# A rewritten order for the last FFN blocks and the first step of the second attention

## The edit

It takes the steps beyond the last block out of the FFN's loop and writes them out by hand, in another order on each engine. The split of the first output weights moves into this part; for it they get the place that the later W_base split had, and that gets tiles of its own. A single Exp is placed there as well. Query unit 4 moves out of step 0 of the attention: its matmuls stand before the first scores, its sine product ahead of step 0, its cosine product and rotation between the maxima and the reciprocal of step 0. The first V split of VectorE moves from after step 0 to before it.

```diff
+        wo_hi0 = split1[:, 0, :].rearrange("p (h n) -> p h n", h=R)
+        wo_lo0 = split1[:, 1, :].rearrange("p (h n) -> p h n", h=R)
...
-                UNITS_AT = {B: (0, 1), B + 1: (2,), B + 2: (3,)}
...
@@ GpSimd, FFN
+                    inner_back(B - 1)
+                    sin_part(pool, 0)
+                    ln_root(pool, 1)
+                    wo_first_lo(0)
+                    wo_first_lo(1)
+                    sin_part(pool, 1)
+                    wo_first_lo(2)
+                    ln_root(pool, 1)
+                    sin_part(pool, 2)
+                    wo_first_lo(3)
+                    sin_part(pool, 3)
@@ VectorE, FFN
+                    inner_round(B - 1)
+                    cos_part(dve, 0, b_u[0])
+                    residual(B - 2)
+                    rotate(dve, 0, 0, 0)
+                    cos_part(dve, 1, b_u[1])
+                    rotate(dve, 1, 0, 1)
+                    residual(B - 1)
+                    for u in (2, 3):
+                        cos_part(dve, u, b_u[u])
+                        rotate(dve, u, 0, u)
@@ ScalarE, FFN
+                    output_lo(B - 4)
+                    act.wait_ge(s_wofirst, 16 * R)
+                    for h in range(R):
+                        act.activation(wo_hi0[:, h, :], wo_first[h], ACT.Copy).then_inc(s_wohi, 1)
+                    swap(act, 0, b_u[0])
+                    output_norm(B - 3)
+                    output_hi(B - 3)
+                    inner_from_psum(B - 1)
+                    output_norm(B - 2)
+                    swap(act, 1, b_u[1])
+                    output_lo(B - 3)
+                    act.activation(exp_first[:, :], neg_half[:, :], ACT.Exp)
+                    output_hi(B - 2)
+                    output_norm(B - 1)
+                    swap(act, 2, b_u[2])
+                    output_lo(B - 2)
+                    swap(act, 3, b_u[3])
+                    output_hi(B - 1)
                     output_lo(B - 1)
@@ TensorE, FFN
+                    output_rest(B - 4)
+                    queries_first(0)
+                    down(B - 2)
+                    transpose_output(B - 3)
+                    transpose_inner(B - 1)
+                    queries_first(1)
+                    output_rest(B - 3)
+                    down(B - 1)
+                    transpose_output(B - 2)
+                    queries_first(2)
+                    output_rest(B - 2)
+                    queries_first(3)
+                    transpose_output(B - 1)
                     output_rest(B - 1)
@@ attention stage
-            wb_hi = split1[:, 0, :].rearrange("p (c n) -> p c n", c=C)
-            wb_lo = split1[:, 1, :].rearrange("p (c n) -> p c n", c=C)
+            wb_hi = alloc(st, "wb_hi", [P, C, D], F32R)
+            wb_lo = alloc(st, "wb_lo", [P, C, D], F32R)
...
-                ahead = (4, 5) if isinstance(k, int) and j == 0 and not last else (j + 5,)
...
+            UNIT_4 = (4, b_q[0], 1, 0, 1)
...
-                run_steps(pool, step, split_first)
+                sin_part(pool, UNIT_4[0])
+                run_steps(pool, step)
...
-                run_steps(act, step, split_first)
+                swap(act, UNIT_4[0], UNIT_4[1])
+                run_steps(act, step)
...
                     if with_scores(j, last):
                         mask_and_max(n, j % 2, j % 8)
+                    if j == 0:
+                        u, src, half, h, _w = UNIT_4
+                        cos_part(dve, u, src)
+                        rotate(dve, u, half, h)
...
-                run_steps(dve, step, v_first)
+                v_first()
+                run_steps(dve, step)
...
+                queries(pe, *UNIT_4)
                 run_steps(pe, step)
```

More of the change, by code:

```diff
@@ L108, in build @@
         s_qmm, s_qswap, s_qt1, s_qt2, s_qrot = (sem(n) for n in ("s_qmm", "s_qswap", "s_qt1", "s_qt2", "s_qrot"))
+        s_wohi, s_wolo = sem("s_wohi"), sem("s_wolo")
+        wo_hi0 = split1[:, 0, :].rearrange("p (h n) -> p h n", h=R)
+        wo_lo0 = split1[:, 1, :].rearrange("p (h n) -> p h n", h=R)
         def by_seq(ap):
@@ L826, in build @@
                 is_ = alloc(st, "is_", [P, 3, NBI], F32)
+                exp_first = alloc(st, "exp_first", [P, 1], F32)
                 i_8 = alloc(st, "i_8", [P, INTER], FP8)
@@ L843, in build @@
                 b_u = [gu[0][0], gu[0][1], gu[1][0], gu[1][1]]
-                UNITS_AT = {B: (0, 1), B + 1: (2,), B + 2: (3,)}
-                def units_at(s):
-                    return UNITS_AT.get(s, ())
                 def output_norms(b):
@@ L878, in inner_back, with wo_first_lo @@
                                            ALU.mult).then_inc(s_iq, 1)
[L880 to L883, removed]
+                    def wo_first_lo(h):
+                        pool.wait_ge(s_wohi, h + 1)
+                        pool.tensor_tensor(wo_lo0[:, h, :], wo_first[h], wo_hi0[:, h, :].bitcast(F32), ALU.subtract)\
+                            .then_inc(s_wolo, 1)
+                    for s in range(B):
+                        if s >= 1:
                             inner_back(s - 1)
@@ L889, in _ @@
                             ln_root(pool, 0)
[L890 to L894, removed]
-                            ln_root(pool, 1)
+                        inner_units(s)
+                        if s >= 2:
+                            ln_root(pool, 1)
+                    inner_back(B - 1)
[9 more added lines that the diff above has]
+                    sin_part(pool, 3)
                 @blk.vector
@@ L910, in inner_round, with residual @@
                                           saturate=False).then_inc(s_i8, 1)
[L912 to L915, removed]
+                    def residual(b):
+                        dve.wait_ge(s_dn, b + 1)
+                        dve.scalar_tensor_tensor(x_res[:, b, :], bd[:, :], tg[:, 2:3], x_res[:, b, :],
+                                                 ALU.mult, ALU.add).then_inc(s_res1, 1)
+                        dve.wait_ge(s_res1, b + 1)
+                        ln_stats(dve, x_res[:, b, :], 1)
+                    for s in range(B):
+                        if s >= 1:
                             inner_round(s - 1)
@@ L918, in _ @@
                             input_scale(dve, input_max(dve, s + 1))
-                        if s < B:
-                            gate_up(s, 0)
+                        gate_up(s, 0)
                         if s + 2 < B:
                             ln_stats(dve, x_res[:, s + 2, :], 0)
-                        if s < B:
-                            gate_up(s, 1)
+                        gate_up(s, 1)
                         if s + 1 < B:
                             input_round(dve, s + 1)
[L927 to L941, removed]
-                            wq_split_lo(dve, s - B + R, s - B + R)
@@ L943, in _ @@
[L943 to L946, removed]
+                        gate_up(s, 2)
+                        dve.wait_ge(s_mul, 3 * s + 3)
+                        need(dve, s_iq, s)
+                        link(dve, dve.tensor_reduce(is_[:, 0, :], to_blocks(inter[:, :]), AX_X, ALU.max,
+                                                    apply_absolute_value=True))
@@ new lines, in _ @@
+                        exponent_scale(dve, is_).then_inc(s_isc, 1)
+                        if s >= 2:
+                            residual(s - 2)
+                        if s >= B - R:
+                            wq_split_lo(dve, s - B + R, s - B + R)
+                    inner_round(B - 1)
[4 more added lines that the diff above has]
+                    rotate(dve, 1, 0, 1)
@@ L973, in output_lo, with output_norm, output_hi @@
                         act.activation(xT_lo[:, :, b * P:(b + 1) * P], by_chunk(bn2[:, :]), ACT.Copy).then_inc(s_n2lo, 1)
+                    def output_norm(b):
+                        need(act, s_n2T, b)
+                        ln_apply(act, x_res[:, b, :], xn2[:, :], 1)
+                    def output_hi(b):
+                        act.wait_ge(s_n2T, b + 1)
+                        act.activation(xT_hi[:, :, b * P:(b + 1) * P], by_chunk(bn2[:, :]), ACT.Copy).then_inc(s_n2hi, 1)
                     x_from_psum(0)
-                    for s in range(B + 3):
-                        if s < B:
-                            silu(s, 0)
+                    for s in range(B):
+                        silu(s, 0)
                         if s >= 4:
@@ L981, in _ @@
                         if s >= 3:
[L982 to L989, removed]
+                            output_norm(s - 3)
+                        silu(s, 1)
+                        silu(s, 2)
+                        if s >= 1:
                             inner_from_psum(s - 1)
@@ L994, in _ @@
                             x_from_psum(s + 1)
-                        if B - R <= s < B:
+                        if s >= B - R:
                             wq_split_hi(act, s - B + R, s - B + R)
                         if s >= 3:
[L998 to L1002, removed]
```

(51 more changed lines are left out.)

## The computation

```python
# B=8 sequences of S=128 tokens, D=512; P=128 partitions
x = x + tanh(g_xattn[0]) * L0_xattn(ctx, ctx, layernorm(x))
x = x + tanh(g_ffn[0])   * L0_ffn(layernorm(x))      # see below
x = x + tanh(g_xattn[1]) * L1_xattn(layernorm(x), ctx, ctx, mask)
x = x + tanh(g_ffn[1])   * L1_ffn(layernorm(x))      # base + sparsemax-routed LoRA

def L0_ffn(x):                       # 512 -> 1376 -> 512, weights quantised to 4 bits,
    inter = silu(mx(x) @ mx(w_gate).T) * (mx(x) @ mx(w_up).T)   # activations to 6 bits,
    return mx(inter) @ mx(w_down).T                              # blocks of 32

def L1_xattn(q, k, v, mask):         # 32 query heads, 8 key/value heads, head size 128
    q, k = rope(q @ wq), rope(k @ wk)                # v @ wv; 4 query heads per kv head
    w = softmax(where(mask, q k.T / sqrt(128), -1e9))
    return concat(w @ v) @ wo
```

## Baseline

| | before |
|---|---|
| time, median of 3 runs | 856.89 us (855.12 to 858.15) |
| profiled execution: its time, its span | 855.91 us, 854.1 us |
| busy: PE, DVE, ACT, POOL | 762.6, 636.6, 465.0, 331.2 us |
| PE busy and granted clock, 300 to 312 us | 8.88 of 12 us, 1.00 |
| PE busy and granted clock, 312 to 325 us | 12.30 of 13 us, 0.87 |
| PE busy and granted clock, 325 to 333 us | 3.18 of 8 us, 0.63 |
| PE busy and granted clock, 340 to 348 us | 8.00 of 8 us, 1.00 |

### Profiler output for the unedited kernel

How to read it: one execution, slowest core, us unless ns; L and a number is a source line. 1 busy time by engine, 2 the same in 40 slices (tenths; PEclk the granted TensorE clock), 3 DMA queues, 4 the chain that set the end, 5 groups by cost and what they waited for, 6 DMA issues and landing times.

```text
span 854.1 us, 12573 instructions
## 1 busy us (share of the span) xinstructions
PE 762.6 (89%) x3904; PEld 604.8 (71%) x3912; DVE 636.6 (75%) x1202; ACT 465.0 (54%) x1168; POOL 331.2 (39%) x298
## 2 busy tenths in 40 slices
PE   2799988666668887999999999999999999998998
PEld 2577866542334566888888888888888888887875
DVE  4489999937887637778777777777877778768755
ACT  3656645433343566665665656656656566655520
POOL 2356666325675535322333223332233322334320
PEclk9699998969997998999999999999999999999999
DMA  8633342133000020301213102103103102200002
GB/s 294 218 124 111 122 136 93 74 120 126 1 2 0 1 75 9 115 25 58 67 26 87 44 18 86 49 13 88 48 13 111 37 1 62 50 0 1 1 2 99
DMA packets 52246, 55.71 MB, mean 65 GB/s; under 512 B 7576, under 2 KB 33304, under 8 KB 52192
## 3 DMA queue, kind: packets, MB, share of 16 engines
q1 hardware_dynamic: 52192, 55.09, 20.4%
HBM read 44.59 MB, written 10.49 MB: 64 GB/s over the span
## 4 chain that ended last, share of the span: by engine, by line
PE 59%; DVE 2%; ACT 1%; issue 1%; POOL 1%; POOLq 0%; ACTq 0%; DVEq 0%
PE c_o L181 7%; PE c_o L180 7%; PE c_q L179 7%; PE c_o L179 7%; PE c_q L181 7%; PE c_q L180 7%; PE c_s L1551 6%; PE c_pt L1558 3%; PE c_ot L179 2%; PE c_ot L181 2%; PE c_ot L180 2%; PE c_o L1679 0%; DVE stats L209 0%; DVE x_res L1419 0%; PE c_q L1632 0%
## 5 line engine op out<-in xcount | busy, mean ns | idle before, releaser
L1259 POOL TENSOR_TENSOR pn<-pr,rinv 128x512 f32<-128x512 f32 x64 | 66.6, 1041 | 327.2 <-DVE rinv L1400 327.2
L1305 ACT ACTIVATE pr<-sc_m,nmax 128x128 f32<-128x128 f32 x256 | 99.7, 391 | 80.1 <-DVE nmax L1395 80.1
L179 PE MATMUL c_o<-wo_hi,oT_hi 128*128 128x512 f32 x256 | 101.5, 396 | 2.1 <-DVE oT_lo L1414 2.1
L181 PE MATMUL c_o<-wo_hi,oT_lo 128*128 128x512 f32 x256 | 101.7, 397 | 0.0
L180 PE MATMUL c_o<-wo_lo,oT_hi 128*128 128x512 f32 x256 | 101.2, 395 | 0.0
L179 PE MATMUL c_q<-xT_hi,split 128*128 128x512 f32 x240 | 100.9, 421 | 0.0
L181 PE MATMUL c_q<-xT_hi,split 128*128 128x512 f32 x240 | 95.3, 397 | 0.0
L180 PE MATMUL c_q<-xT_lo,split 128*128 128x512 f32 x240 | 94.5, 394 | 0.0
L151 DVE TENSOR_TENSOR r_cos<-c_q,tab 128x512 f32<-128x512 f32 x60 | 41.5, 691 | 63.4 <-ACT r_swap L141 63.4
L146 POOL TENSOR_TENSOR r_sin<-r_swap,tab 128x512 f32<-128x512 f32 x64 | 82.6, 1291 | 10.2 <-ACT r_swap L141 9.2
L1323 ACT ACTIVATE oT_hi<-c_ot 128x512 fp32r<-128x512 f32 x64 | 38.3, 599 | 87.9 <-PE c_ot L181 87.8
(11 more groups left out here) (284 smaller groups left out, 1953.0 us busy)
## 6 DMA issues: line engine op xcount, KB each, us to landing
raw<-in_L_xattn_wq_dram SPq DMA_DIRECT2D x32, 256.0 KB, 4.3
wo_raw<-in_L_xattn_wo_dram SPq DMA_DIRECT2D x28, 256.0 KB, 2.7
kt_scratch<-k_rot SPq DMA_DIRECT2D x16, 256.0 KB, 2.1
v_scratch<-v_out SPq DMA_DIRECT2D x16, 256.0 KB, 2.5
raw<-kt_scratch SPq DMA_DIRECT2D x8, 512.0 KB, 3.6
raw<-v_scratch SPq DMA_DIRECT2D x8, 512.0 KB, 5.0
raw<-in_L_ffn_w_down_dram SPq DMA_DIRECT2D x8, 344.0 KB, 3.8
raw<-in_L_ffn_w_gate_dram SPq DMA_DIRECT2D x10, 256.0 KB, 4.0
```

The lines of the kernel that those rows point to most:

```text
L179: pe.matmul(out_ap, lhs[0], rhs[0], start=start, stop=False)
L181: return pe.matmul(out_ap, lhs[1], rhs[0], start=False, stop=stop)
L1259: pool.tensor_tensor(pn[:, :, :], pr[:, :, :], rinv[:, :].unsqueeze(2).broadcast_to([P, R, S]), ALU.mult).then_inc(s_nrm, 1)
L1305: last = act.activation(pr[:, h, :], sc_m[:, h, :], ACT.Exp, bias=nmax[:, 1, h:h + 1], scale=L1_SCALE, accum_out=rsum[:, h:h + 1])
```

## Measured

Run time stayed within half a per cent, down by 0.41%.

The changed kernel takes 853.12 us (median of 8 runs, 852.49 to 853.27); the kernel before, run beside it, 856.35 us (median of 8). The ratio is 0.9959 with a 95% interval of 0.9949 to 0.997, that is 2.6 to 4.4 us less. The profiled execution took 852.49 us with a span of 850.7 us, 3.4 us less than the span before.

The account below looks back on a forecast made before the run. From step 3 of the second attention on, TensorE was taken to bound the kernel, so gains ahead of it reach the end. 856.9 - 7 (wait and clock) + 1 (short softmax cover) = 850.9 us, range 847.8 to 854.2 us.

Parts of the forecast that it names:

- All three of its terms: 7 us removed before step 3, about 1 us given back in the softmax cover, the FFN tail's end about unchanged.
- the 6.01 us of GpSimd's subtractions between steps 0 and 1 hold up VectorE and so TensorE: Attention step 1: GpSimd's 6.01 us of subtractions delay VectorE, so TensorE stands 5.1 us before the first weighing of V.
- wait and clock together give 7 us: Attention steps 1 and 2: the 5.1 us TensorE wait and about 2 us of lower clock both go, 7 us.
- the shorter cover for the softmax costs 1 us: Attention step 0: one query unit, about 2.7 us, covers a 4.8 us softmax instead of two; TensorE about 1 us short.
- the tail, with the split moved into it, ends where it did: FFN tail: the stage ends near where it was, at 311.5 to 312 us.
- the sum of its series: End of the FFN tail: last normalisation, swaps 2 and 3, sines, one more subtraction, last rotation, ending at 311.5 to 312 us.
- The way to the other side: FFN tail and softmax cover: subtractions hold up residuals and rotations by 6 us, short cover costs 2 us more; 858.5 us.

## Review

### Why the prediction was right, and where it missed

The main cause of the measured outcome is that TensorE no longer stands before the first weighing of V and no longer starts at half speed after it. That stretch, from the last query matmul ahead of it to the scores of step 3, took 15.62 us before and 10.08 us after, 5.54 us less, with a wait of 0.7 us instead of 5.1 us. The wait fell because GpSimd's subtractions no longer lengthen three operations of VectorE ahead of it (2.9 us) and because VectorE's V split no longer stands among them. With the split of the first output weights alone moved out, the stretch took 11.56 us (4.1 us less than before), with everything but that move 12.80 us (2.8 us less), with the V split alone moved ahead 14.79 us (0.8 us less). So the split is the larger part when it is moved first, and half when it is moved last. Of the 5.5 us 2.2 us were given back ahead of the wait: 0.6 us in the FFN's tail, 1.6 us at the start of the attention. What remains, 3.3 us, agrees with the measured 3.2 us (856.35 to 853.12 us).

The forecast was 850.9 us, 6 us less; about half of that came, inside the range. All three of its terms were off, and in the same direction, so no two errors cancelled.

- **That the 6.01 us of GpSimd's subtractions between steps 0 and 1 hold up VectorE and so TensorE: right.** Three operations of VectorE that ran beside them lost 2.9 us to them, and the wait fell by just that, 5.1 to 2.2 us, when they alone went. The rest of the fall is the V split, which no longer stands in the chain (5.1 to 3.3 us by itself, of which 0.8 us is its length undisturbed), and TensorE coming 1.2 us later for lack of probabilities. The forecast took the wait for the work of one culprit.
- **That wait and clock together give 7 us: too much by 0.9.** Without the new wait in it the stretch gave 6.1 us. A wait of 0.7 us stayed. The clock's part came, the scores of step 2 taking 1.05 us instead of 1.91, but with its neighbours it gave about 1.7 us and not 2: from the first weighing of V to the second matmul of the next query unit it took 4.29 us before and 2.59 us after, the new wait left out. The forecast also set the timeline's 1.91 us beside 0.89 us of the chain; the timeline's own length at full speed is 1.05 us.
- **That the shorter cover for the softmax costs 1 us: too little by 1.2.** The wait of step 0's transposes came as forecast, 1.2 us; a second one of 0.6 us in step 1 was not in the sum, nor 0.5 us of lower clock at the start of the stage, which was down from the first matmul, where before the first scores still took 1.13 us. That last part need not belong to the change: with the V split alone moved, behind the old tail, the first scores took 2.05 us too.
- **That the tail, with the split moved into it, ends where it did: too little by 0.6.** The step that failed is the sum of its series, in which a subtraction was counted by its own length on GpSimd alone. The stretch took 26.44 us instead of 25.86. With the split out of it the new order took 24.66 us, so the order had up to 1.2 us to give (the old order, run again without a change to it, once took 25.23 us, so it may be half of that) and the split cost 1.8. The rotations of units 1 and 2 stood beside a subtraction each and took 1.70 and 1.67 us instead of 0.69, and the last sine product waited for the second of them; with two subtractions moved clear of the rotations the stretch took 25.08 us. That VectorE loses an operation's time to GpSimd had been read in the attention stage and was not carried over to the place to which the same work moved.
- **The way to the other side,** 6 us lost in the tail and 2 us more for the short cover, came only in part: the split lost 1.8 us in the tail, not 6, and the start of the attention and the second wait cost 1.2 us more than the sum had. Its terms on top of 850.9 us make 858.9 us, not the 858.5 us given for it.

The missed 0.9, 1.2 and 0.6 us make up the difference between 6 and 3.3 us. The stretches add up exactly for the two executions that were profiled; how far they hold for others is not shown, as two executions of the old tail differed by 0.6 us and the clock at the start of the attention differed too. How the 3.2 us are shared among the parts of the change depends on the order in which they are made: the split alone gave a ratio of 0.9977, everything but the split 0.9972, both 0.9959. They remove the same wait, and by the traces the split costs in the tail what the order saves there or more.

### What to carry to other kernels

Work that holds up a neighbour where it stands may hold up the next neighbour where it is moved: look in the new place at what runs beside it, not only at whether the engine has room, and at what stands behind it on its own engine. A long wait of one engine can be a chain of several lengthened operations; put the lengthened ones beside their normal lengths and add, and the sum tells how much one cause can give. And where a stage is left waiting less, see whether something else (here the softmax, with half its cover gone) is next in line.

### What the runs showed of the hardware

**Some operations of VectorE take about 1 us longer beside a subtraction of GpSimd.** Beside GpSimd's 128x512 subtractions from SBUF to SBUF, VectorE's rotation took 1.67 to 1.71 us instead of 0.69, the V split 1.88 instead of 0.82, and a negation of four numbers for each partition 1.01 instead of 0.17; the mask, which reads the scores from PSUM (0.68 us), and the maximum, which reads SBUF (0.69 us), were not lengthened. In the changed kernel the rotation at 300.78 us ended at 302.48, 0.55 us after the subtraction at 300.63 had. The Trainium skill says in "SBUF — State Buffer", section "SBUF: two separate sides", that a VectorE operation with two SBUF inputs, such as the rotation and the V split, and a GpSimd operation that reads SBUF take a shared pair of ports by turns: the one that starts first has it for its whole length, and "the other fully blocks". This case's traces agree as far as they show it: the rotation began 0.15 us after the subtraction, took 1.0 us more than alone, and ended only after it. GpSimd lost time too: four subtractions took 6.01 us between the steps, and two took 2.54 us where VectorE stood idle (with the two subtractions moved clear of the rotations).

**How long the lower clock lasts after a stage boundary differs between executions.** In all kernels TensorE stood for 1.4 to 2.7 us there. The kernel before and the one with the V split alone moved have the same tail and both stood for 1.44 us, and the first scores took 1.13 us in the one and 2.05 us in the other. Of the query matmuls behind it, nine ran at the lower level (0.43 us from one to the next instead of 0.23, 1.2 GHz instead of 2.4) in the changed kernel, eight with the split back, all twelve with the subtractions moved. The Trainium skill says in "TensorE: Matmul & The Clock Gate", section "What's actually happening", that the count of slow matmuls at a kernel's start varies between runs of the same kernel. The first pair of traces agrees for a stage boundary inside a kernel. The eight to twelve come from three kernels that begin the attention with the same matmuls but reach it by different tails, so how much of that is chance is not shown.

**One and the same wait may or may not bring the clock down.** All the kernels wait 2.1 us for oT_lo near 770 us. In the changed kernel (first) and in that with the split of the output weights alone moved (second), the windows of that time are:

```profile
770.00:780.00 10.00, 9.37 (x52) 7.65 (x51) 6.97 (x16) 6.54 (x24) 3.02 (x4) 1.00 0.01 2
```

```profile
770.00:780.00 10.00, 9.61 (x44) 7.69 (x43) 6.38 (x16) 5.18 (x15) 3.01 (x4) 0.83 0.01 2
```

The second had a granted clock of 0.83 after the wait, and was the only one of the seven profiles that had. It needed 1.4 us more from step 3 to the end (852.5 - 337.65 us against 850.7 - 337.24). All of that lies behind this wait: from step 3 to its end both took 431.9 us, and from there to the next scores 4.03 and 5.63 us; 0.2 us of that came back later. That is as much as many parts of this change are worth; whether it explains the spread of the times (851.59 to 856.61 us for that kernel) was not tried.
